# Two plain additions in place of one strided sum of gelu squares, in a newly ordered four-stage transformer kernel

### Which function is being tuned?

```python
# x: (2, 1024, 128)
x = layernorm(x + attention0(x))         # 16 heads; pattern = square(q.k / 8) * causal; x + z @ Wo.T
x = layernorm(x + fp4_mlp(x))            # x, h and weights quantized to fp4 in blocks of 16; silu(gate) * up
x = layernorm(x + attention1(x))         # the one that the change computes in another way
x = layernorm(x + ffn(x))                # gelu(x @ w1 + b1) @ w2 + b2

def attention1(inputs):                  # keys, values: (512, 128)
    scores = einsum('bld,sd->bls', inputs, keys)
    g = gelu(scores)
    l2 = norm(g, axis=-1, keepdims=True) # over the 512 keys: a sum of squares
    w = g / l2 * sqrt(512)
    return einsum('bls,sv->blv', w, values)
```

### Which lines change?

VectorE's strided reduction over four chunks becomes an addition of two halves in place (`chunk_pairs`) and an addition of what is left (`chunk_sums`), for units 4 to 8. The call lists of TensorE, ScalarE, VectorE and GpSimd are also replaced by new ones, and with them the tables `BANK` and `PSUM_TURNS`. Which calls are made is otherwise the same.

```diff
 BANK = {
-    "project": (1, 5, 1, 1, 6, 5, 5, 5),
+    "project": (5, 3, 3, 3, 6, 5, 3, 5),
...
             def chunk_sums(u):
-                dve.wait_ge(s["square_g"], u + 1)
                 wait(dve, "turn_sums", u - 1)
-                dve.tensor_reduce(g_sum[:, 0:wide(u) * P], chunks_of(g_sq[:, :], u).rearrange("p c t -> p t c"), AX.X, ALU.add)\
+                dve.wait_ge(s["chunk_pairs"], u + 1 - SUMS_FROM)
+                squares = chunks_of(g_sq[:, :], u)
+                dve.tensor_tensor(g_sum[:, 0:wide(u) * P], squares[:, 0, :], squares[:, 1, :], ALU.add)\
                    .then_inc(s["chunk_sums"], 1)
...
+            def chunk_pairs(u):
+                dve.wait_ge(s["square_g"], u + 1)
+                squares = chunks_of(g_sq[:, :], u)
+                dve.tensor_tensor(squares[:, 0:2, :], squares[:, 0:2, :], squares[:, 2:4, :], ALU.add)\
+                   .then_inc(s["chunk_pairs"], 1)
...
             project(0)
             project(1)
-            hold("transpose_qk", 0, 8)
+            hold("transpose_qk", 0, 6)
             transpose_qk(0)
+            hold("scores0a", 0, 7)
+            scores0(0)
             project(2)
-            hold("scores0a", 0, 1)
-            scores0(0)
-            hold("scores1b", 0, 4)
+            centre_values(0)
             scores1(0)
+            project(3)
+            transpose_last(1)
+            add_state(0)
             transpose_qk(1)
...
             qx_grid(7)
+            chunk_pairs(4)
             qx_add(7)
+            chunk_sums(4)
...
             qx_out(7)
-            chunk_sums(4)
-            mean_squares(4)
+            ln3_in(4)
...
```

More of the change, by code:

```diff
@@ L78 @@
-    "ffn_up_b": (3, 7, 7, 7, 2, 2, 4, 6, 6),
-    "ffn_up_a": (4, 2, 6, 1, 5, 6, 6, 7, 5),
-    "ffn_down": (3, 5, 3, 1, 3, 3, 5, 7, 7),
+    "project": (5, 3, 3, 3, 6, 5, 3, 5),
+    "transpose_qk": (7, 6, 5, 7, 6, 3, 7, 4),
+    "scores0a": (1, 1, 1, 6, 1, 5, 1, 3),
+    "scores0b": (5, 3, 3, 4, 3, 1, 5, 5),
+    "centre_values": (7,),
+    "scores1a": (5, 1, 3, 1, 6, 5, 5, 1),
+    "scores1b": (1, 3, 5, 5, 1, 1, 1, 5),
+    "transpose_last": (1, 7, 3, 4, 5, 2, 4, 1),
+    "centre_w2": (2,),
@@ new lines @@
+    "transpose_rq": (6, 3, 7, 5, 3, 7, 1, 2),
+    "z_state": (7, 5, 7, 5, 7, 7, 7, 1),
+    "turn_state": (6, 2, 5, 7, 3, 4, 7),
+    "output_projection": (7, 7, 7, 4, 3, 4, 7, 4, 2),
+    "transpose_feats": (1, 1, 3, 3, 6, 5, 3, 3),
+    "turn_gate_up": (1,),
+    "transpose_xq": (4, 3, 2, 5, 7, 6, 3, 7, 6),
+    "gate": (1, 3, 1, 1, 5, 3, 1, 5, 1),
+    "up": (3, 1, 5, 5, 5, 1, 3, 5, 3),
+    "turn_down": (5,),
+    "transpose_h": (6, 1, 1, 1, 5, 5, 1, 6, 5),
+    "mlp_down": (6, 1, 2, 1, 3, 6, 2, 6, 6),
@@ L81 @@
+    "transpose_x2": (5, 1, 7, 5, 2, 7, 2, 5, 2),
+    "key_scores_a": (3, 7, 7, 7, 6, 4, 2, 1, 5),
+    "key_scores_b": (5, 3, 7, 5, 1, 3, 7, 7, 6),
+    "weigh_values": (4, 3, 2, 7, 3, 5, 4, 7, 3),
+    "sum_squares": (2, 6, 1, 6),
+    "turn_sums": (7, 4, 1, 5, 4, 1, 1, 7, 7),
+    "transpose_x3": (4, 6, 1, 7, 3, 2, 2, 7, 2),
+    "ffn_up_b": (7, 3, 6, 4, 7, 1, 1, 7, 2),
+    "ffn_up_a": (3, 4, 7, 1, 3, 5, 4, 1, 7),
+    "ffn_down": (3, 5, 7, 5, 6, 3, 2, 1, 1),
 }
@@ L740, in _ @@
-            hold("centre_w2", 0, 1)
-            project(3)
+            transpose_qk(2)
             centre_w2(0)
-            add_state(0)
+            scores0(1)
             transpose_rq(0)
-            transpose_qk(2)
-            hold("scores0a", 1, 1)
-            scores0(1)
+            hold("z_state", 0, 7)
+            scores1(1)
+            add_state(1)
             z_pattern(0)
-            add_state(1)
-            transpose_last(1)
-            scores1(1)
+            turn_state(0)
@@ L768, in _ @@
-            project(5)
-            turn_gate_up(0)
-            hold("scores0b", 3, 5)
+            z_pattern(1)
+            turn_gate_up(0)
+            output_projection(1)
+            scores1(2)
+            add_state(2)
+            transpose_rq(2)
+            turn_state(1)
+            transpose_feats(2)
+            project(5)
+            transpose_qk(3)
             transpose_xq(0)
             transpose_last(2)
+            gate(0)
             scores0(3)
-            gate(0)
             up(0)
-            transpose_qk(4)
@@ L777, in _ @@
-            add_state(3)
-            transpose_last(3)
+            transpose_rq(3)
             z_state(2)
             scores1(3)
-            transpose_rq(3)
+            transpose_feats(3)
+            add_state(3)
+            transpose_qk(4)
+            turn_state(2)
+            transpose_last(3)
             z_pattern(2)
-            transpose_feats(3)
+            transpose_xq(1)
             turn_down(0)
             output_projection(2)
-            transpose_xq(1)
             gate(1)
+            up(1)
@@ L788, in _ @@
             transpose_h(0)
-            up(1)
+            z_state(3)
+            turn_state(3)
             mlp_down(0)
             scores0(4)
-            z_state(3)
             z_pattern(3)
+            project(6)
             scores1(4)
             transpose_x2(0)
-            project(6)
-            turn_state(3)
+            add_state(4)
+            transpose_last(4)
+            output_projection(3)
             transpose_rq(4)
+            transpose_feats(4)
             key_scores_a(0)
@@ L828, in _ @@
             transpose_h(2)
+            transpose_qk(6)
             sum_squares(1)
-            transpose_feats(5)
-            transpose_qk(6)
+            transpose_last(6)
             transpose_xq(3)
-            transpose_rq(5)
             mlp_down(2)
             turn_sums(1)
-            transpose_last(6)
+            transpose_feats(5)
+            transpose_x3(0)
             gate(3)
-            transpose_x3(0)
+            ffn_up_b(0)
             up(3)
+            transpose_qk(7)
@@ L854, in _ @@
             ffn_down_b(0)
-            transpose_xq(4)
+            output_projection(5)
             key_scores_a(2)
+            gate(4)
+            transpose_h(3)
+            key_scores_b(2)
             transpose_feats(6)
-            transpose_h(3)
-            gate(4)
             up(4)
             mlp_down(3)
+            weigh_values_a(2)
+            z_state(6)
             scores0(7)
             transpose_rq(6)
-            weigh_values_a(2)
-            z_state(6)
             weigh_values_b(2)
+            z_pattern(6)
@@ L899, in _ @@
             transpose_x2(4)
+            transpose_x3(2)
+            turn_sums(3)
             mlp_down(5)
+            key_scores_b(4)
+            output_projection(8)
+            key_scores_a(4)
+            ffn_down_a(1)
+            ffn_up_a(2)
             ffn_up_b(2)
-            key_scores_b(4)
-            ffn_down_a(1)
-            key_scores_a(4)
+            weigh_values_a(4)
+            weigh_values_b(4)
+            transpose_x3(3)
+            transpose_h(6)
             ffn_down_b(1)
-            output_projection(8)
@@ L923, in _ @@
             ffn_down_b(2)
+            ffn_up_a(3)
+            key_scores_a(6)
             key_scores_b(6)
+            transpose_x3(4)
+            ffn_up_b(3)
+            turn_sums(5)
             transpose_xq(8)
-            key_scores_a(6)
-            ffn_up_a(3)
+            weigh_values_a(5)
+            weigh_values_b(5)
             gate(8)
             transpose_h(7)
-            weigh_values_a(5)
-            turn_sums(5)
-            weigh_values_b(5)
-            transpose_x3(4)
@@ L934, in _ @@
             up(8)
+            ffn_down_a(3)
             mlp_down(7)
+            ffn_down_b(3)
             ffn_up_b(4)
             weigh_values_a(6)
-            ffn_down_a(3)
-            ffn_down_b(3)
+            ffn_up_a(4)
+            turn_sums(6)
+            transpose_x3(5)
             transpose_x2(7)
-            ffn_up_a(4)
-            transpose_x3(5)
-            turn_sums(6)
+            weigh_values_b(6)
+            transpose_h(8)
+            key_scores_b(7)
             key_scores_a(7)
-            key_scores_b(7)
@@ L946, in _ @@
-            weigh_values_b(6)
-            weigh_values_a(7)
-            transpose_h(8)
+            mlp_down(8)
             ffn_up_a(5)
-            ffn_up_b(5)
-            mlp_down(8)
-            turn_sums(7)
             ffn_down_a(4)
             ffn_down_b(4)
+            turn_sums(7)
+            transpose_x2(8)
+            ffn_up_b(5)
+            weigh_values_a(7)
             transpose_x3(6)
+            key_scores_a(8)
+            key_scores_b(8)
             weigh_values_b(7)
-            transpose_x2(8)
+            ffn_up_a(6)
@@ L1259, in _ @@
             copy_values(0)
-            spread_rq(0)
+            square_feats(0)
+            square_qk(2)
             square1a(0)
+            square1b(0)
+            copy_k(1)
             widen_q(1)
+            copy_w2(0)
+            square_feats(1)
+            square_qk(3)
+            copy_last(1)
+            square0b(1)
+            square0a(1)
```

(518 more changed lines are left out.)

434 lines of the change are left out of this document (153 added, 281 removed), and 4 rows, old and new, of the table BANK.

### What does the profiler show before the change?

How to read it: one execution, slowest core, us unless ns; L and a number is a source line. 1 busy time by engine, 2 the same in 40 slices (tenths; PEclk the granted TensorE clock), 3 DMA queues, 4 the chain that set the end, 5 groups by cost and what they waited for, 6 DMA issues and landing times. The chain is left out here.

```text
span 208.6 us, 5566 instructions
## 1 busy us (share of the span) xinstructions
PE 195.1 (94%) x1880; PEld 152.0 (73%) x1880; DVE 174.5 (84%) x419; ACT 162.6 (78%) x426; POOL 84.0 (40%) x115
## 2 busy tenths in 40 slices
PE   7988977998989999999999999999999999999982
PEld 6655644764587678667868876976889887999972
DVE  1599999899999999899998999869989898882410
ACT  2179987998595779996888969668848689689993
POOL 7204429133607401702854082355632513325442
PEclk9999999999999999999999999999999999999999
DMA  6950001010001000000000000000000000001011
GB/s 181 338 184 0 5 3 52 3 50 0 3 2 53 0 3 27 3 0 6 0 0 3 0 5 0 3 2 3 25 3 2 0 28 0 2 25 30 16 35 53
DMA packets 6684, 5.99 MB, mean 29 GB/s; under 512 B 897, under 2 KB 6017, under 8 KB 6657
## 3 DMA queue, kind: packets, MB, share of 16 engines
q1 hardware_dynamic: 6080, 4.79, 7.4%
q10 hardware_dynamic: 576, 0.84, 1.2%
HBM read 4.58 MB, written 1.05 MB: 27 GB/s over the span
## 5 line engine op out<-in xcount | busy, mean ns | idle before, releaser
L2333 POOL TENSOR_SCALAR_AFFINE_SELECT pat<-pat 128x1024 f32<-128x1024 f32 x32 | 37.7, 1196 | 36.2 <-ACT pat L985 36.2
L985 ACT ACTIVATE pat<-psum 128x1024 f32<-128x1024 f32 x32 | 32.2, 1023 | 7.5 <-PE psum L507 7.3
L2316 POOL TENSOR_TENSOR ln_rstd<-ln_sums,minus_half 128x2 f32<-128x2 f32 (+1 forms) x27 | 19.4, 724 | 25.3 <-ACT x L985 25.2
L507 PE MATMUL psum<-q_wide,k_t 32*128 32x512 f32 x128 | 18.2, 638 | 3.5 <-DVE v_raw L1655 1.3
L701 PE MATMUL psum<-down_raw,w_sb 128*128 128x256 f32 (+1 forms) x72 | 17.2, 364 | 0.6 <-ACT down_raw L985 0.6
L985 ACT ACTIVATE x<-y 128x129 f32<-128x129 f32 x47 | 14.2, 309 | 4.4 <-DVE y L1873 3.6
L985 ACT ACTIVATE x<-y,ln_rstd 128x128 f32<-128x128 f32 x47 | 16.1, 402 | 2.0 <-POOL ln_rstd L2316 1.7
L672 PE MATMUL psum<-values,g 128*128 128x128 f32 x128 | 17.0, 277 | 0.0
L672 PEld LDWEIGHTS psum<-values,g 128*128 128x128 f32 x128 | 15.6, 192 | 1.5 <-issue 1.4
L672 PE MATMUL psum<-w_sb,h 128*128 128x128 f32 x128 | 16.6, 276 | 0.0
L2352 POOL TENSOR_TENSOR g_inv<-g_ms,minus_half 128x2 f32<-128x2 f32 (+1 forms) x9 | 7.1, 791 | 22.8 <-DVE g_ms L1887 22.8
(11 more groups left out here) (151 smaller groups left out, 498.0 us busy)
## 6 DMA issues: line engine op xcount, KB each, us to landing
xt_in<-in_x_t SPq DMA_DIRECT2D x8, 128.0 KB, 3.6
x_in<-in_x SPq DMA_DIRECT2D x8, 128.0 KB, 3.4
out_dram<-x SPq DMA_DIRECT2D x7, 128.0 KB, 2.1
gu_raw<-in_w_gu ACTq DMA_DIRECT2D x1, 384.0 KB, 6.5
keys<-in_keys_t SPq DMA_DIRECT2D x1, 256.0 KB, 5.5
g<-in_vals_t SPq DMA_DIRECT2D x1, 256.0 KB, 5.5
w_sb<-in_w SPq DMA_DIRECT2D x1, 256.0 KB, 4.2
h<-in_w_t SPq DMA_DIRECT2D x1, 256.0 KB, 4.0
```

The costliest lines, as they stand in the source:

```text
L507: mm = pe.matmul(at(stage + "ab"[gr // 2], u, 2)[:, gr % 2, :], k_t[u % 2][own, b, :], q_wide[u % 2][own, b, :, :], start=True, stop=True)
L985: return nc.scalar.activation(dst, src, func, **kw)
L2316: pool.tensor_tensor(ln.rstd[:, 0:wide(u)], ln.sums[:, 0:wide(u)], minus_half[:, 0:wide(u)], ALU.pow)\
L2333: pool.affine_select(out=part, in_=part, compare_op=ALU.is_ge, fill=0.0, base=0, pattern=[[0, 2 * HG], [1, P]], channel_multiplier=-1).the ...
```

### How long did it take before?

| What | Value |
|---|---|
| Time, median of 3 runs | 209.81 us (209.59 to 209.86) |
| The profiled execution: time, span | 210.4 us, 208.6 us |
| TensorE matmul (PE) busy | 195.1 us, 94% of the span |
| TensorE weight load (PEld) busy | 152.0 us, 73% |
| VectorE (DVE) busy | 174.5 us, 84%, 419 instructions |
| ScalarE (ACT) busy | 162.6 us, 78% |
| GpSimd (POOL) busy | 84.0 us, 40% |
| Mean granted TensorE clock | 0.998 of full speed |

### What did the forecast say?

The prediction took TensorE to bound the kernel where VectorE's operation changes. It summed 209.8 - 0.5 (shorter sums) - 0.2 (new call lists) = 209.1 us, with a range of 207.3 to 210.9 us.

### What happened to the run time?

Run time went down by 1.3%.

| What | Before | After |
|---|---|---|
| Median | 209.70 us (209.34 to 209.86, 4 runs) | 207.16 us (206.74 to 207.62, 4 runs) |
| Profiled execution: time, span | 210.4 us, 208.6 us | 206.74 us, 205.0 us |
| PE busy | 195.1 us, 94% | 192.6 us, 94% |
| DVE busy | 174.5 us, 84% | 171.6 us, 84% |

The ratio of the times is 0.9873, with a 95% interval of 0.9852 to 0.9894: 2.5 us faster.

The account below looks back on a forecast made before the run.

Parts of the forecast that it names:

- TensorE bounds the late part: Where VectorE's operation changes: TensorE matmuls busy 14.61 of 15 us from 165 to 180 us, all 15 from 180 to 195.
- The additions: Replacing five strided sums: VectorE saves 3.4 us, but only 0.5 us of gain, from weight loads that waited for sums.
- The new lists, counted as 0.2 us: Whole run: better order wins back TensorE idle time between 30 and 60 us; 0.2 us gain, over 1 us uncertainty.
- The two terms: Gains of 0.5 us from the shorter sums and 0.2 us from the new call lists, both subtracted from 209.8 us.
- The way to a slower time: First 60 us: new interleaving makes TensorE wait some 1.5 us more, ending about 210.8 us; slower by over 0.2%: 0.31.

### Why was the prediction right in direction and too small?

I predicted 209.1 us (range 207.3 to 210.9); the kernel took 207.16 us, a little below the range. The main cause of the 2.5 us is that TensorE's new list wastes less time between its matmuls from about 106 us on, where the same matmul work took 52.7 us in place of 54.2, and that the shorter sums keep the last part of that list from waiting: it took 42.7 us in place of 43.8, and 44.7 where the new lists had to do with the strided sum.

- **TensorE bounds the late part: right, but read wrongly.** It does: ten extra whole-array matmuls there, 2.2 us of work, made the changed kernel some 2 us longer (209.53 us). But I took busy shares of 97% to 100% for a limit that only fewer waits could move. At equal matmul work the stretch from about 106 to 160 us fell from 54.2 to 52.7 us, and TensorE showed busy throughout in both. Its list there changes between the whole array, 32 rows and 32 columns of it 17 times, not 24. Ten extra 32-row matmuls put between whole-array ones cost 3.0 us more by the medians than ten whole-array ones of the same columns, and 3.7 us by the starts of the calls in the two traces: 0.30 to 0.37 us for each way in and out. The seven changes fewer, at half of that each, are worth 1.0 to 1.3 us, an estimate that takes the same price for 32 columns, which no run priced. In the traces, the time from call to call beyond the matmul work fell by 1.0 us at the changes and by 0.4 us in the calls right behind them. The cause of the last 0.2 us, elsewhere in that stretch, was not tested.
- **The additions: right, in the old lists.** I estimated 1.10 us for a wide unit and 0.5 us of gain. They measure 1.09 us, and with the additions put alone into the old kernel the time fell by 0.5 us, from 209.81 to 209.29.
- **The new lists, counted as 0.2 us: the term that failed.** I sought their gain where TensorE shows idle time, in the first 60 us. From 10 to 85 us of matmul work, about the first 107 us, the changed kernel is 0.2 us longer than before; the gain lies later, in time that the profile calls busy. With the strided sum put back into them, the new lists gained 0.6 us (209.18 beside 209.81); beside the additions they are worth 2.1 us (207.16 against 209.29 with the additions alone).
- **The two terms were added as if independent: wrong.** The new lists with the strided sum gained 0.35%, the additions alone 0.33%, and both together 1.27%, some 1.2 us more than the two. With the strided sum, the weight loads of the new list waited 1.8 us for three sums; with the additions no wait for a sum is listed. How much of this waiting a better place for the strided sum would have spared was not tried.
- **The way to a slower time** that I named, 1.5 us more waiting in the first 60 us, did not come about: TensorE was busy 27.51 us in place of 27.06 from 30 to 60 us, and the 75 us of matmul work from 10 to 85 took 90.8 us in place of 90.5. I called VectorE loaded most from 30 to 60 us, 29.38 of 30; from 10 to 30 us it is busy 20.00 of 20, which changes nothing in the sum.

The Trainium skill, TensorEngine Tiling (Array Packing), section Key Properties, says that changing the tiling mode drains TensorE. The runs show a cost that fits this, 0.30 us by the times for a whole-array to 32-row change and back; that a drain is what takes it, no trace shows.

Two runs aimed at the same question missed. Moving six calls in TensorE's list of the changed kernel, so that six pairs of part-array calls (on 32 rows or 32 columns) stood apart, gave 211.37 us, and moving seven in the old one, so that seven pairs stood together, gave 211.17 us. Each moved the time at shape changes in the expected direction, by 1.8 us, and each made TensorE wait elsewhere, for 2.3 us in the one and 3.4 us in the other. So in these two tries moving calls in TensorE's list alone lost more than grouping could give. The new lists have the saving with the lists of all four engines made anew; whether it takes that was not tried.

### What carries over to other kernels?

When an engine is busy all the time, compare the starts of its calls at equal work, not its busy share: changes of shape and short waits hide in busy time. A cheaper operation and an order of work that asks for its result earlier should be priced together, because each may be worth little alone. Moving calls in a tightly woven list tests the whole list; to price one suspected cost, add it in pairs of otherwise equal probes.

### What did the runs show of the hardware that was not expected?

In the traces of ten whole-array and ten 32-row matmuls at the same places, leaving whole-array matmuls for a 32-row one cost 0.09 us, returning cost 0.2 us, and the call right behind took 0.06 us more where it is a transpose and 0.10 us more where it is not: 0.37 us in the mean, beside 0.30 us by the medians of the times. None of it shows as idle time of TensorE. Two neighbouring part-array calls that both use 32 columns pay almost nothing between them: in the changed kernel `g_sq` starts 1.77 us after `pat`, whose 64 records are 64 x 0.111 / 4 = 1.78 us of work.
